# A four-layer graph network: PSUM operands on VectorE, an overlapped projection and loads in advance

**Profile.** The page is one execution under the profiler, slowest core; times in us unless marked ns, Lnnn a source line. Parts: engine busy times, 40 slices in busy tenths (PEclk is TensorE's granted clock), DMA queues, the critical chain, the costliest instruction groups (busy, mean ns, idle before and its releaser), DMA issues. The chain is left out here.

```text
span 15721.7 us, 109679 instructions
## 1 busy us (share of the span) xinstructions
PE 6750.0 (43%) x30570; PEld 5743.2 (37%) x30571; DVE 3360.6 (21%) x6077; ACT 1060.5 (7%) x2079; POOL 9446.8 (60%) x9490
## 2 busy tenths in 40 slices
PE   3334333333333444443444444565555566333333
PEld 2333333333332323232333333435555553333333
DVE  4222222000001111121333333342111113211111
ACT  1000000000000000000111111140000001000000
POOL 2666666666666666665555555306666661566666
PEclk8555555555555555555556565575555557555555
DMA  3111111111111222222111111122222222211121
GB/s 91 47 47 48 47 48 44 48 48 47 48 49 48 56 56 57 56 62 50 41 43 44 44 44 44 44 88 83 84 84 82 83 86 79 67 53 54 53 55 52
DMA packets 502639, 904.96 MB, mean 58 GB/s; under 512 B 171986, under 2 KB 324471, under 8 KB 500897
## 3 DMA queue, kind: packets, MB, share of 16 engines
q0 software_dynamic: 301056, 623.59, 15.6%
q1 hardware_dynamic: 201412, 279.27, 5.4%
HBM read 795.34 MB, written 106.87 MB: 57 GB/s over the span
## 5 line engine op out<-in xcount | busy, mean ns | idle before, releaser
L761 POOL DMA_INDIRECT work<-rows_a,index x4704 | 4662.6, 991 | 2321.7 <-issue 1536.7
L823 PE MATMUL psum<-onehot,work 128*128 128x80 f32 x12544 | 2711.8, 412 | 4532.9 <-DMA work<-rows_a,index 3148.6
L823 PEld LDWEIGHTS psum<-onehot,work 128*128 128x128 f32 x12544 | 2621.6, 321 | 4634.7 <-issue 4632.0
L761 POOL DMA_INDIRECT work<-rows_b,index x3136 | 3169.4, 1011 | 1654.9 <-issue 1065.2
L1276 POOL DMA_INDIRECT regionC<-attention_rows,index x1568 | 1568.7, 1000 | 1216.3 <-PE psum L1373 662.5
L905 DVE TENSOR_TENSOR regionA<-regionA,psum 128x80 f32 x980 | 229.8, 234 | 5314.3 <-remote 3291.0
L823 PE MATMUL psum<-onehot,regionB 128*128 128x80 f32 x3136 | 751.0, 411 | 667.3 <-issue 499.1
L823 PEld LDWEIGHTS psum<-onehot,regionB 128*128 128x128 f32 x3136 | 716.9, 327 | 708.4 <-issue 702.4
L834 PE MATMUL psum<-onehot,regionB 128*128 128x80 f32 x3136 | 749.8, 411 | 438.6 <-issue 438.0
L834 PEld LDWEIGHTS psum<-onehot,regionB 128*128 128x128 f32 x3136 | 715.9, 328 | 436.4 <-issue 436.1
L871 DVE TENSOR_TENSOR onehot<-rel_n,window 128x1280 f32<-128x1280 f32 x490 | 730.8, 1492 | 183.0 <-issue 178.4
(11 more groups left out here) (327 smaller groups left out, 6417.5 us busy)
## 6 DMA issues: line engine op xcount, KB each, us to landing
regionB<-in_edge_attr SPq DMA_DIRECT2D x195, 512.0 KB
work<-rows_a,index POOLq DMA_INDIRECT x4704
work<-rows_b,index POOLq DMA_INDIRECT x3136
regionC<-attention_rows,index POOLq DMA_INDIRECT x1568
x_transposed<-regionA SPq DMA_DIRECT2D x75, 250.0 KB, 6.2
rows_a<-regionC SPq DMA_DIRECT2D x50, 250.0 KB
h_transposed<-regionB SPq DMA_DIRECT2D x50, 250.0 KB, 5.4
regionB<-h_transposed SPq DMA_DIRECT2D x2, 6250.0 KB, 25.5
```

The costliest lines, as they stand in the source:

```text
L761: pool.indirect_dma_start(rows3[h][:, t, :], None, table, bass.IndirectOffsetOnAxis(ap=net.index[:, k, h * ST + t:h * ST + t + 1], axis=0) ...
L823: last = nc.tensor.matmul(bank_of(h, q, 0), msgs3[h][:, t, 0:D], onehot[:, h * ST + t, :], start=(k == 0), stop=(k == GT - 1))
```

**Starting point.**

- median of 3 runs: 15733.22 us (15726.45 to 15736.87)
- the profiled execution: 15723.52 us, its span 15721.7 us
- PE busy: 6750.0 us (43%)
- DVE busy: 3360.6 us (21%)
- ACT busy: 1060.5 us (7%)
- POOL busy: 9446.8 us (60%)
- TensorE clock, mean granted: 0.551 of full speed
- DMA: 904.96 MB, mean 58 GB/s

**Reference program.**

```python
def _L0_gnn_ref(x, edge_index, W0, b0, W1, b1, W2, b2):
    inv = 1.0 / (count + 1.0)                       # count: edges into each node
    for W, b in ((W0, b0), (W1, b1), (W2, b2)):
        agg = jax.ops.segment_sum(x[src], dst, num_segments=n)
        x = jax.nn.relu(jnp.concatenate([x, agg * inv[:, None]], axis=-1) @ W + b)
    return x
def _L1_gnn_ref(...):                               # self loops added to the edges
    h = layer_norm(x, ln1_g, ln1_b)
    xh = (h @ W).reshape(n, H, C)                   # H = 4, C = 32
    alpha = leaky_relu(a_src[src] + a_dst[dst], 0.2)
    alpha = softmax of alpha over the edges of each dst
    h = segment_sum(xh[src] * alpha[:, :, None], dst).reshape(n, H * C) + gat_b + x
    hn = layer_norm(h, ln2_g, ln2_b)
    return h + gelu(hn @ w1 + b1) @ w2 + b2
def _L2_gnn_ref(h, edge_index, edge_attr, eps, ...):
    aggr = segment_sum(relu(h[src] + edge_attr), dst)
    z = relu(batchnorm(((1.0 + eps) * h + aggr) @ W1, g1, b1))
    return relu(batchnorm(z @ W2, g2, b2)) + h
def _L3_gnn_ref(x, edge_attr, edge_index):
    return x + segment_sum(x[src] + edge_attr, dst)

for layer in (L0, L1, L2, L3):
    h = jnp.maximum(_layernorm(x), 0.0)
    x = x + layer(h)
# x is 12500 x 128, 200000 edges sorted by dst, edge_attr 200000 x 128, float32
```

**Change tried.** In the plain passes the comparison's window moves to PSUM, a half's two groups share one PSUM bank and are added when both are summed. The edge pass is a function of its own: ACT copies each half's attributes into PSUM in four pieces, and VectorE adds them to the gathered rows; the messages of a half are made before the sums of the previous iteration are added; the one-hot is now the weights of the matmul, and message and attribute rows are its moving operand together (256 columns), so the sums come transposed and are turned back; two addresses are read by one load. In the attention pass the transposed one-hot is made by a comparison of rows that are loaded with broadcast from HBM, in place of transposes and copies, and the factors of the messages and the window lie in PSUM. Project's second norm and projection run one chunk behind the first. The loads of the dense stages are split or issued in an earlier stage, and only what a step needs is waited for.

```diff
+LEAD = 4
...
+            for k in range(5):
+                sp.dma_start(net.C[0:SUB, k * 20 * D:(k + 1) * 20 * D].rearrange("p (t f) -> p t f", f=D),
+                             net.dram["x"][k * 2500:(k + 1) * 2500, :]
+                             .rearrange("(t p) f -> p t f", p=SUB)).then_inc(features, 16)
...
+            for a in range(2):
+                sp.dma_start(net.RELROW[:, a, :].rearrange("p (q e) -> p q e", e=TILE),
+                             rel4_f.rearrange("p (q a e) -> p a q e", a=2, e=TILE)[:, a]).then_inc(wrote, 16)
...
-            if first:
-                for k in range(5):
-                    sp.dma_start(Cc[0:SUB, k * 20 * D:(k + 1) * 20 * D].rearrange("p (t f) -> p t f", f=D),
-                                 net.dram["x"][k * 2500:(k + 1) * 2500, :]
-                                 .rearrange("(t p) f -> p t f", p=SUB)).then_inc(s["loaded"], 16)
-            else:
-                sp.dma_start(A[:, 0:N], net.XT).then_inc(s["loaded"], 16)
+            if not first:
+                sp.dma_start(A[:, 0:LEAD * CH], net.XT[:, 0:LEAD * CH]).then_inc(s["loaded"], 16)
+                sp.dma_start(A[:, LEAD * CH:N], net.XT[:, LEAD * CH:N]).then_inc(s["rest"], 16)
...
-    NB = 2 * GPH
-    bank_of = lambda h, q, k: net.psum[0:high[k], (h * SG + q) % NB * 512 + k * W:(h * SG + q) % NB * 512 + (k + 1) * W]
+    bank_of = lambda h, q, k: net.psum[0:high[k], h * 512 + (k * SG + q) * W:h * 512 + (k * SG + q + 1) * W]
+    window = net.psum[:, 2 * 512:2 * 512 + W]
...
+                def compare(i, h):
+                    dve.wait_ge(summed[h], (r * NIT + i) * SG + SG)
+                    nc.vector.tensor_tensor(
+                        onehot[:, h * ST:(h + 1) * ST, :],
+                        net.rel_n[:, bass.ds(i * 2 * HALF + h * ST, ST)].unsqueeze(2)
+                        .broadcast_to([P, ST, W]),
+                        window.unsqueeze(1).broadcast_to([P, ST, W]),
...
+                def add(i, h):
+                    n = r * NIT + i
+                    for q in range(SG):
+                        at = dve.value_load(net.base_now[0:1, bass.ds(i * 2 * GPH + h * SG + q, 1)],
+                                            min_val=0, max_val=N)
+                        dve.wait_ge(summed[h], n * SG + 2 * SG)
+                        dve.wait_ge(added, n * 2 * GPH + 2 * GPH + h * SG + q)
+                        if extra:
+                            nc.vector.tensor_tensor(Cc[0:high[1], bass.ds(at, W)], Cc[0:high[1], bass.ds(at, W)],
+                                                    bank_of(h, q, 1),
+                                                    ALU.add)
+                        nc.vector.tensor_tensor(A[:, bass.ds(at, W)], A[:, bass.ds(at, W)],
+                                                bank_of(h, q, 0), ALU.add
+                                                ).then_inc(added, 1)
+                def all_added(count):
...
+def edge_pass(net, table):
+    rows = [net.work[:, h * HALF * XW:h * HALF * XW + WIDE] for h in range(2)]
+    attr = [B[:, (2 + h) * WIDE:(3 + h) * WIDE] for h in range(2)]
+    msgs = [[B[:, (4 * k + h) * WIDE:(4 * k + h + 1) * WIDE] for h in range(2)] for k in range(2)]
+    both = [[B[:, (2 * k + h) * WIDE:(2 * k + h + 3) * WIDE].rearrange("p (k r) -> p k r", k=3)[:, ::2, :]
+             for h in range(2)] for k in range(2)]
+    onehot = [net.onehot[:, h, :, :] for h in range(2)]
+    staged = [net.wtmp[0:W, h * 512:(h + 1) * 512] for h in range(2)]
+    bank = lambda k: net.psum[:, k * 512:(k + 1) * 512]
+    window = bank(4)[:, 0:W]
+    PIECES = 4
+    piece = lambda x, p: x[:, p * WIDE // PIECES:(p + 1) * WIDE // PIECES]
+    lifted = lambda p: bank(5 + p % 3)
...
+                def gather(i, n, k):
+                    pool.wait_ge(index_ready, r * (NIT + 1) + i + 1)
+                    for h in range(2):
+                        pool.wait_ge(message[h], n + 1)
+                        pool.sem_inc(moved, 1)
+                        for t in range(HALF):
+                            pool.indirect_dma_start(
+                                rows[h][:, t * D:(t + 1) * D], None, table,
+                                bass.IndirectOffsetOnAxis(ap=net.index[:, k, h * HALF + t:h * HALF + t + 1], axis=0)
+                            ).then_inc(gathered[h], 16)
...
+                def lift(n, h, p):
+                    S.copy(lifted(p), piece(attr[h], p)).then_inc(attr_up[h], 1)
+                def turn(i, n, k):
+                    for h in range(2):
+                        act.wait_ge(attr_loaded[h], n * 32 + 32)
+                        act.wait_ge(message[1 - h], n + (2 if h else 1))
+                        act.sem_inc(moved, 1)
+                        for p in range(PIECES - 1):
+                            lift(n, h, p)
+                        act.wait_ge(piece_taken[h], n + 1)
+                        act.sem_inc(moved, 1)
+                        lift(n, h, PIECES - 1)
+                        act.wait_ge(message[h], n + 2)
+                        S.activation(msgs[k][h], msgs[k][h], ACT.Relu).then_inc(relued[h], 1)
+                        act.wait_ge(packed[h], n + 2)
+                        act.wait_ge(turned[h], n + 1)
+                        S.copy(staged[h], bank(h)[0:W, :]).then_inc(copied[h], 1)
+                each(act, r, turn)
...
+                pe.wait_ge(cleared, r + 1)
+                def turn(i, n, k):
+                    for h in range(2):
+                        pe.wait_ge(onehot_ready[h], r * (NIT + 1 - h) + i + 1)
+                        pe.wait_ge(copied[h], n + 1)
+                        pe.wait_ge(relued[h], n + 1)
+                        for q in range(GPH):
+                            for t in range(q * GT, (q + 1) * GT):
+                                m = T.matmul(bank(h)[0:W, q * 2 * D:(q + 1) * 2 * D].rearrange("p (a f) -> p a f", a=2),
+                                             onehot[h][:, t, :], both[k][h][:, :, t * D:(t + 1) * D],
+                                             start=(t == q * GT), stop=(t == q * GT + GT - 1))
+                        m.then_inc(packed[h], 1)
+                        pe.wait_ge(copied[h], n + 2)
+                        pe.wait_ge(added[h], n + 1)
+                        for x in range(2 * GPH):
+                            t = T.transpose(bank(2 + h)[:, x * W:(x + 1) * W], staged[h][:, x * D:(x + 1) * D],
+                                            net.ident[0:W, 0:W])
+                        t.then_inc(turned[h], 1)
+                each(pe, r, turn)
...
+                def add(i, n, k, h):
+                    _, at = nc.values_load_multi_w_load_instructions(
+                        net.base_now[0:1, bass.ds(i * 2 * GPH + h * GPH, GPH)], engines=(mybir.EngineType.DVE,),
+                        min_val=0, max_val=N,
+                        skip_runtime_bounds_check_because="base_now is kept at N or below where it is written")
+                    dve.wait_ge(turned[h], n + 2)
+                    dve.wait_ge(added[1 - h], n + (2 if h else 1))
+                    for q in range(GPH):
+                        if q:
+                            dve.wait_ge(sums, n * 6 + h * 3 + 2)
+                        for a in range(2):
+                            region = A if a == k else Cc
+                            done = added[h] if (q, a) == (GPH - 1, 1) else sums
+                            V.tensor_tensor(region[:, bass.ds(at[q], W)], region[:, bass.ds(at[q], W)],
+                                            bank(2 + h)[:, (2 * q + a) * W:(2 * q + a + 1) * W], ALU.add
+                                            ).then_inc(done, 1)
+                def turn(i, n, k):
+                    first = isinstance(i, int)
+                    stage_index(net, i + 1 if first else dve.snap(i + 1), 1 - k).then_inc(index_ready, 1)
+                    for h in range(2):
+                        dve.wait_ge(gathered[h], n * 256 + 256)
+                        for p in range(PIECES):
+                            dve.wait_ge(attr_up[h], n * PIECES + p + 1)
+                            x = V.tensor_tensor(piece(msgs[k][h], p), piece(rows[h], p), lifted(p), ALU.add)
+                            if p == 0:
+                                x.then_inc(piece_taken[h], 1)
+                        x.then_inc(message[h], 1)
+                        if not first:
+                            add(dve.snap(i - 1), dve.snap(n - 1), 1 - k, h)
+                        if h == 0:
+                            compare(i, n, 1)
+                        else:
+                            compare(i + 1 if first else dve.snap(i + 1), dve.snap(n + 1), 0)
+                compare(0, None, 0)
+                each(dve, r, turn)
...
     def vector(self, dve, c):
         net = self.net
         V, A, B, Cc = net.nc.vector, net.col(net.A, c), net.col(net.B, c), net.col(net.C, c)
         V.tensor_tensor(A, A, Cc, ALU.mult).then_inc(self.average, 1)
```

(134 more changed lines are left out.)

491 lines of the change are left out of this document (288 added, 203 removed).

**Predicted.** GpSimd's 9,408 row gathers, 0.94 us each with 0.30 us between, set an untouched 11.7 ms floor. Savings above it of 150, 380, 300, 60 and 100 us sum to 990 us, giving 14,740 us, range 14,250 to 15,250.

**Effect.** Change in run time: -0.70%.

| | before | after |
|---|---|---|
| median | 15731.86 us (15689.94 to 15750.18, 10 runs) | 15621.08 us (15589.46 to 15629.62, 10 runs) |
| profiled execution, its span | 15723.52, 15721.7 us | 15603.22, 15601.3 us |

The ratio is 0.9930 (0.9920 to 0.9939): faster by 0.7%, 111 us, where 990 us were forecast. The time lies outside the range.

The account below looks back on a forecast made before the run.

Parts of the forecast that it names:

- clashes of the four plain passes: Plain passes: gathers slowed beside VectorE compares with both operands in SBUF; moving the window to PSUM was counted at 150 us.
- projection overlapped with the gathers: Plain pass with the projection: the overlapped projection should give 60 us, the study's own estimate.
- edge pass, clashes, message order, wider matmuls: Edge pass: messages before the previous round's sums and fewer, wider matmuls should free most held gathers; with clashes 380 us.
- attention pass: Attention pass: 662 us lost waiting for TensorE; dropping transposes and ACT's one-hot copies should give, with clashes, 300 us.
- loads split or begun earlier: Five dense stages: loads of 6.25 MB split or moved ahead should give about 100 us, the study's own estimate.
- Clashes: Gathers started beside a VectorE compare with both operands in SBUF took 1.74 us; PSUM operands should end most such lengthening.
- The strongest way to slower: ACT's longer chain before each message and new broadcast loads hold gathers longer than removed waits, about 15,850 us; slower 0.04.

**Why the prediction failed in size.**

**Main cause.** The kernel became 0.7% faster (15731.86 to 15621.08 us) and not 6%, because the waits that the change was to shorten end at an event which the gathers themselves hold back. A gather buffer is free once TensorE's sums of it are reported. While GpSimd issued gathers back to back, that report came up to 17 us behind the matmuls' recorded ends in the plain passes (196 of 343 over 3 us late after the change, 153 of 357 before) and up to 29 us in the edge pass (54 before the change). Most late reports came some 5 us after the last gather of the burst, about a quarter while gathers were still being issued. What was taken off the burst or the other engines ran largely into the same pause: the gathers lost 451 us of lengthening and the pauses ahead of the halves grew by 362. Four runs show it. With half of the matmuls left out of the plain passes TensorE worked 336 us less in one of them (798.5 to 462.5), and the pass became 21 us shorter of 2260. With only the window of the compares put back into SBUF, 244 us of clash returned and 147 of it came out of the pauses. With GpSimd made to stop after each half, none of 388 reports was late and the add followed the matmuls in 0.2 us (this kernel took 18,051 us, for want of overlap). And in the edge pass with the attributes added from SBUF and both halves' messages made first, one report was held for 53 us, through more than two halves' gathers without a break, and came 7.3 us after the last of them.

Term by term, forecast against the two profiles (span shorter by 120 us):

| term | forecast | measured |
|---|---|---|
| clashes of the four plain passes (150), projection overlapped with the gathers (60) | 210 | 57 in three plain passes, 56 in the one with the projection |
| edge pass, clashes, message order, wider matmuls | 380 | 21 |
| attention pass | 300 | -81 |
| loads split or begun earlier | 100 | 67 between and around the passes |

**Clashes: mechanism right, size wrong.** A gather beside the compare fell from 1.74 to 0.95 us, and lengthening from 523 to 72 us in all. The prediction allowed that the waits might swallow part of it in the four plain passes, and counted 150 us, about half of the 294 us that the clashes came to there. In the three without the projection 219 us of clash fell to 15 and 57 us were won, as the pauses grew in each (243 to 273, 226 to 272, 217 to 264 us).

**Edge pass: the failed step.** The prediction said: "Making messages before the previous round's sums, and fewer, wider matmuls, should free most". That took a wait that the profile ends with the message add as the price of that add and of what stands before it in order. The wait grew from 349.7 to 459.3 us, although TensorE's work in the pass fell from 1410 to 953 us. In the kernel after, the add waits for ACT's copy of the attributes, and that stands in ACT's order behind a copy of TensorE's sums, which waits for their report. Without the copies of attributes into PSUM the pass took 2422 us, with both halves' messages made first as well 2411, against 2444: neither of these orders is the price of the wait. A third path to the same report was left in every run: the next attributes are loaded only when the sums are reported, and in the last of these kernels the message adds waited 684.7 us for such loads. A kernel whose message hangs on no report of TensorE was not run. The copies themselves are worth nothing or less: the kernel without them stood at 0.9919 of before, with them at 0.9930, intervals 0.9903 to 0.9936 and 0.9920 to 0.9939, and on one chip the pass took 2422 us without them and 2451 to 2465 with them.

**Attention pass: the same step.** The prediction put the 662 us of waiting for TensorE down to its transposes and to ACT's copies of the one-hot, and counted 300 us. The transposes went, TensorE's work fell from 1154 to 1049 us, and the wait rose to 798 us. The copy of the nodes' own scores out of PSUM, one of the last steps before rows can be refilled, started 46.5 us after the burst began before, 46.6 after (medians). Behind it VectorE went on at 46.6 us before and at 48.2 after; its adds of earlier sums, which stand ahead in its order, began at 38.9 and 45.4. From burst to burst it was 54.9 us before and 56.9 after, which over 46 bursts is the size of the loss. Of the 81 us by which the pass grew, part may be spread: with the same code in it, it took 2670 to 2834 us in the profiles of six other kernels, of which four from one chip lie at 2801 to 2834. With a sixteenth of the broadcast load it took 2748 us, where the whole load took 2775 and, on the same chip, 2811. So the load explains 63 us at most. That the 300 us did not come is shown; that the change itself cost 81 us is not.

**Projection and loads.** 60 us were forecast for the projection. Its pass became 56 us shorter in all, while its clashes fell from 75 to 12 us and its pauses stayed (283 to 284), so the projection itself may have given little; no run parts the two. Of the loads' 100 us, 67 came between and around the passes, and no run had the loads alone.

**The strongest way to slower**, ACT's longer chain and the broadcast loads, did happen in part (edge wait +110 us, attention +136), and was outweighed. But neither ACT's copies nor the load proved to be its main cause.

**What stays open.** Why TensorE's reports come late while GpSimd gathers, and whether the report alone is held or TensorE's work too, whose recorded ends are modelled: no run parted the issuing of the descriptors, their transfers and the semaphore traffic. Whether more row buffers, which would let GpSimd go on while reports are held, only move the pause was not tried. Nor is it known why the pass with the projection took 122 us longer with half of the matmuls left out.

**What to carry to other kernels.**

Before a wait is priced at the work of the engine that it is put down to, look for the end of that work in the timeline: where the consumer starts 10 us and more behind a producer's recorded end, with nothing between them, less work for the producer may bring next to nothing (here 21 us for 336). Then take something large out of the suspected engine (here half the matmuls) in one run before the order of its work is rebuilt. And before an order is blamed, list every wait that leads to the same report: in the edge pass there were three, ACT's copy, VectorE's adds and the attribute load. And two losses on one path, a longer burst and a pause after it, are not added: removing the first may only uncover the second, here 362 of 451 us.

**What the runs showed of the hardware.**

- Semaphore updates of TensorE's matmuls came up to 17 us late (plain passes), 29 us (edge pass after) and 54 us (edge pass before) while GpSimd issued indirect gathers 1.25 us apart, most of them some 5 us after the last gather (up to 8.4 us with half of the matmuls left out); 0.2 us after the matmuls with no gather under way. The Trainium skill (SBUF — State Buffer, "SBUF: two separate sides") says that TensorE waits on no one within the engines' side of SBUF; no run here shows whether its reads waited, and the sentence does not explain these updates.
- Halving TensorE's work in a pass (35% to 21% of its time busy) left the granted clock at 0.51 of full speed, near the lower of its two levels (1.2 GHz).
- The same attention pass differed by up to 164 us between profiles (2670 to 2834 us), more than the whole effect of the change, and by 33 us between four profiles from one chip. The kernel before took 15,630.63 us (one run), 15,731.72 and 15,785.44 us on three chips. So small differences are compared on one chip.
